# Up projections of two gated layers by a seven-product block scheme

## What was changed

For each gate and up tile, the two output tiles (gate, up) and two halves of the input width form a 2 x 2 block matrix, and the two halves of the input width with even and odd token tiles form another. Their product is computed with seven block products of two slices each in place of eight. The partial products stay in three PSUM banks and are accumulated on; ScalarE copies three intermediate sums out, VectorE makes three additions and the two multiplications. GpSimd forms the weight sums (`sums`), ScalarE and GpSimd split them; VectorE and GpSimd form the activation sums once a layer. The first two tiles of M and F, and E, stay as before. Blocks are now 4, 2, 4, 4 (M) and 3, 4, 4 (F). The two first token tiles are staged and multiplied in two parts, all tiles but the last ("early") and the last ("late"), with the last unit's fourth product between. The loops of the up phases are unrolled.

```diff
-    blocks = [Block("M", 0, 6, False), Block("M", 6, 4, False), Block("M", 10, 4, True),
-              Block("F", 0, 6, False), Block("F", 6, 5, True),
+    blocks = [Block("M", 0, 4, False), Block("M", 4, 2, False), Block("M", 6, 4, False), Block("M", 10, 4, True),
+              Block("F", 0, 3, False), Block("F", 3, 4, False), Block("F", 7, 4, True),
...
+            # GpSimd
+            def sums(layer, tile):
...
+                step(pool.tensor_tensor(rx[s][:, 0, :], w[:, 2, :], w[:, 3, :], ALU.add))
+                step(pool.tensor_tensor(rx[s][:, 1, :], rx[s][:, 0, :], w[:, 0, :], ALU.subtract))
+                pool.tensor_tensor(w[:, 2, :], w[:, 0, :], w[:, 2, :], ALU.subtract).then_inc(S[f"sums{s}"], 1)
+                pool.tensor_tensor(rx[s][:, 2, :], w[:, 1, :], rx[s][:, 1, :], ALU.subtract
+                                   ).then_inc(S[f"sums{s}"], 1)
...
+                for u in b.units:
...
+                    if not first:
+                        lo_up(*freed)
+                    if u.last:
+                        for v in range(2):
+                            stage_lo(b, v, v, "early")
+                    if not first and sevens(*freed):
+                        lo_sums(*freed)
+                    if not first and not u.last:
+                        prepare(*own)
...
+                if b.seven:
+                    for u in range(2):
+                        stage_lo(b, u, u, "late")
...
+                    for p in range(1, NT // 2):
+                        for u in range(2):
+                            stage_lo(b, 2 * p + u, u)
+                        if p == 1 and len(b.units) > 1:
+                            prepare(*own)
+                        if p == 2:
+                            rest_of(*own)
...
+            # ScalarE
+            def unit(b, u):
...
+                copy(gate_even[u.bank][:, :], bank[b0][:, :], "top_done")
...
+                    hi_up(*freed)
...
+                copy(up_odd[u.bank][:, :], bank[b2][:, :], "fifth_done")
...
+                    hi_sums(*freed)
+                if u.last:
...
+                        stage_h(b, v, v, "early")
+                act.wait_ge(S["m6_mm"], u.index + 1)
+                copy(gate_odd[u.bank][:, :], bank[b0][:, :], "second_done")
+                act.wait_ge(S["c11_done"], u.index + 1)
+                act.activation(gate_even[u.bank][:, :], gate_even[u.bank][:, :], ACT.Silu).then_inc(S["g11_done"], 1)
+                if u.at % 2 == 0:
+                    hi_down(b, u.at // 2)
+                act.wait_ge(S["c12_done"], u.index + 1)
+                act.activation(gate_odd[u.bank][:, :], gate_odd[u.bank][:, :], ACT.Silu).then_inc(S["g12_done"], 1)
+                if u.last:
+                    for v in range(2):
+                        stage_h(b, v, v, "late")
...
+            # VectorE
+            def unit(b, u):
...
+                dve.tensor_tensor(even[:, :], even[:, :], bank[b1][:, :], ALU.add).then_inc(S["c11_done"], 1)
+                if u.at % 2 == 0:
+                    lo_down(b, u.at // 2)
...
+                dve.tensor_tensor(odd[:, :], odd[:, :], bank[b2][:, :], ALU.add).then_inc(S["c12_done"], 1)
...
+                dve.tensor_tensor(up[:, :], up[:, :], bank[b0][:, :], ALU.add).then_inc(S["c22_done"], 1)
...
+                dve.tensor_tensor(of_h(u, 1), of_row(odd), of_row(up), ALU.mult).then_inc(S["odd_done"], 1)
...
+                dve.tensor_tensor(of_h(u, 0), of_row(even), of_bank(b0), ALU.mult).then_inc(S["even_done"], 1)
...
+            # TensorE
+            def seven(u, number):
...
+                out, fresh, weights, moving = {
+                    1: (b0, True, lambda k: w_in(0, k), lambda k: tokens(k, 0)),
+                    2: (b1, True, lambda k: w_in(0, 2 + k), lambda k: tokens(2 + k, 0)),
+                    3: (b2, False, lambda k: w_sum(2, k), lambda k: tokens(2 + k, 1)),
+                    4: (b0, False, lambda k: w_in(1, 2 + k), lambda k: tokens(k, 1)),
+                    5: (b2, True, lambda k: w_sum(0, k), lambda k: x_sum(0, k)),
+                    6: (b0, False, lambda k: w_sum(1, k), lambda k: x_sum(1, k)),
+                    7: (b0, False, lambda k: w_in(1, k), lambda k: x_sum(2, k))}[number]
+                for k in range(2):
+                    ins = mm3(of_bank(out), *weights(k), *moving(k), fresh and k == 0, k == 1, not fresh)
+                ins.then_inc(S[f"m{number}_mm"], 1)
...
+            def fourth(b, u):
+
+                pe.wait_ge(S["c22_done"], u.index + 1)
...
+                seven(u, 4)
...
+            def unit(b, u, former):
...
+                seven(u, 1)
+                if former is not None:
+                    fourth(b, former)
...
+                seven(u, 5)
...
+                seven(u, 2)
+                pe.wait_ge(S["top_done"], u.index + 1)
...
+                seven(u, 6)
+                pe.wait_ge(S["fifth_done"], u.index + 1)
+                seven(u, 3)
+                pe.wait_ge(S["second_done"], u.index + 1)
...
+                seven(u, 7)
...
+                if b.seven:
+                    down(b, 0, 0, "early")
+                    fourth(b, former)
+                    down(b, 1, 1, "early")
+                    for u in range(2):
+                        down(b, u, u, "late")
```

More of the change, by code:

```diff
@@ L88, in plan @@
     for i, b in enumerate(blocks):
-        b.group1 = b.group0 + 2 * b.tiles
-        b.next_up = next((n for n in blocks[i + 1:] if not n.attention), None)
+        b.group1 = b.group0 + 2 * b.straight
         before = blocks[i - 1] if i else ssd
@@ L95, in plan, with use, down_use, heir @@
         b.fresh = b.pending is not None
-    return blocks
+    return blocks, units
+TILES = {"M": 14, "F": 11, "E": 8}
+PIECES = 5
+BANKS = ((0, 1, 2), (4, 5, 3))
+def use(layer, tile):
+    slot = tile % 2
+    count = (PIECES + 1 - slot) // 2
+    for other in "MFE":
+        if other == layer:
+            return count + tile // 2
+        count += (TILES[other] + 1 - slot) // 2
+def down_use(blocks, b, p):
+    return 1 + sum(len(o.pairs) for o in blocks[:blocks.index(b)]) + p
+def heir(layer, tile):
+    if tile + 2 < TILES[layer]:
+        return layer, tile + 2
+    if layer == "E":
+        return None
+    other = "F" if layer == "M" else "E"
+    return other, tile % 2 if (tile + 2 - TILES[layer]) % 2 != tile % 2 else tile + 2 - TILES[layer]
+def sevens(layer, tile):
+    return layer in "MF" and tile >= 2
+def seven_use(layer, tile):
+    slot = tile % 2
+    return tile // 2 - 1 if layer == "M" else 6 + tile // 2 - 1
 def build_program(nc, t):
-    blocks = plan()
+    blocks, units = plan()
     here = [16512]
@@ L288, in _, with load_up, load_down @@
             load_gain(2, gamma)
[L290 to L306, removed]
+            def load_up(layer, tile):
+                s = tile % 2
+                w = (1 if layer == "E" else 2) * KD * P
+                raw_load(s, use(layer, tile), raw[s][:, 0:w], t["up_" + layer][tile])
+            def load_down(b, p):
+                n = b.pairs[p]
+                raw_load(2, down_use(blocks, b, p), raw[2][:, 0:n * D].rearrange("p (k n) -> p k n", k=n),
+                         t["down_" + b.layer][b.first + 2 * p:b.first + 2 * p + n].rearrange("k p n -> p k n"))
             def load_wout(i):
@@ L314, in _ @@
             load_win(4)
-            for s in range(2):
-                load_up(blocks[0], 0, s)
+            ups = [(layer, tile) for layer in "MFE" for tile in range(TILES[layer])]
+            for layer, tile in ups[:2]:
+                load_up(layer, tile)
+            ahead = 2
             for b in blocks:
[L318 to L330, removed]
+                for p in range(len(b.pairs)):
+                    load_down(b, p)
+                    for layer, tile in ups[ahead:ahead + b.pairs[p]]:
+                        load_up(layer, tile)
+                    ahead += b.pairs[p]
             def store(p, u):
@@ new lines, in third_sum @@
+            def third_sum(b):
+                wait(pool, "xT_lo_done", b.norm0)
+                three, other = quarters(part[2][:, :, :]), quarters(rest[2][:, :, :])
+                pool.tensor_tensor(three, halves(xT_hi, 1, 1).bitcast(F32), halves(xT_hi, 0, 1).bitcast(F32), ALU.subtract)
+                step(pool.tensor_tensor(other, halves(xT_lo, 1, 1).bitcast(F32), halves(xT_lo, 0, 1).bitcast(F32),
+                                        ALU.subtract))
+                pool.tensor_tensor(three, three, other, ALU.add).then_inc(S["xs_sum3"], 1)
@@ L393, in _ @@
             for s in range(2):
-                lo_up(blocks[0], 0, s)
+                lo_up("M", s)
             def decays(c):
@@ L464, in add_shared, with prepare @@
                                    shared[:, bass.ds(tile, 1), :], ALU.add).then_inc(S["both_done"], 1)
[L466 to L487, removed]
+            def prepare(layer, tile):
+                if sevens(layer, tile):
+                    sums(layer, tile)
```

(169 more changed lines are left out.)

474 lines of the change are left out of this document (305 added, 169 removed).

## The program it belongs to

```python
mlp = silu(h2 @ gate_w.T) * (h2 @ up_w.T) @ down_w.T          # M, 512 -> 1792 -> 512
...
up = jnp.einsum('td,fd->tf', xf, W_up)                        # F, 512 -> 1376 -> 512
gate = jax.nn.silu(jnp.einsum('td,fd->tf', xf, W_gate))
h = gate * up
y = jnp.einsum('tf,df->td', h, W_down)
...
h = jax.nn.relu(jnp.einsum('bsh,hi->bsi', hidden_states, up_w)) ** 2   # E, up projection not gated
```

## The kernel as it stood

| what | value |
|---|---|
| time, median of 3 (lowest to highest) | 783.29 us (783.14 to 784.52) |
| the profiled execution: its time, its span | 787.93 us, 786.0 us |
| mean granted TensorE clock | 0.987 |
| busy share PE, PEld | 94%, 73% |
| busy share DVE, ACT, POOL | 44%, 35%, 29% |
| chain of waits: PE, DVE, DMA, issue, ACT, POOL | 75%, 12%, 4%, 4%, 3%, 1% |

### One profiled run, no edit

One profiled execution on the slowest core, in us unless ns is written; L12 is line 12 of the kernel. 1 busy time (PEld: TensorE's weight loads), 2 busy tenths in 40 slices (PEclk: granted clock), 3 DMA queues, 4 the chain that ended last, 5 costly groups with the idle time before them and its releaser, 6 DMA issues.

```text
span 786.0 us, 9768 instructions
## 1 busy us (share of the span) xinstructions
PE 736.1 (94%) x3232; PEld 577.0 (73%) x3232; DVE 344.9 (44%) x780; ACT 276.7 (35%) x485; POOL 225.2 (29%) x156
## 2 busy tenths in 40 slices
PE   3899899998899999999999999999999999999990
PEld 1577645776788888888887888888877876787770
DVE  4755533798511111121128511113117894542577
ACT  2323416663222311221135422321224665324432
POOL 2110033664022540261243022630234201412431
PEclk9999999999999999999999999999999999999996
DMA  7698102000012200120220021200110002101002
GB/s 269 222 257 203 54 1 80 1 2 1 28 56 77 81 0 28 59 74 1 80 75 6 28 80 54 80 1 27 40 54 27 1 0 55 54 1 27 1 27 80
DMA packets 15665, 45.03 MB, mean 57 GB/s; under 512 B 2064, under 2 KB 2064, under 8 KB 14608
## 3 DMA queue, kind: packets, MB, share of 16 engines
q1 hardware_dynamic: 14768, 38.32, 14.6%
q0 software_dynamic: 864, 6.29, 3.9%
HBM read 42.51 MB, written 2.10 MB: 57 GB/s over the span
## 4 chain that ended last, share of the span: by engine, by line
PE 75%; DVE 12%; DMA 4%; issue 4%; ACT 3%; POOL 1%; SPq 0%; DVEq 0%; ACTq 0%; POOLq 0%
PE bank L1270 22%; PE bank L1272 22%; PE bank L1271 22%; PE bank L1367 4%; DMA raw<-in_w_in 3%; PE bank L1279 2%; DVE rt L905 1%; DMA lat_fc<-in_fc 1%; DVE acc L967 1%; DVE xT_lo L915 1%; DVE stat L881 1%; PE bank L1307 1%; PE bank L1315 1%; DVE y L1061 1%; DVE ry L906 1%
## 5 line engine op out<-in xcount | busy, mean ns | idle before, releaser
L1270 PE MATMUL bank<-xT_hi,up_hi 128*128 128x512 f32 x544 | 214.6, 395 | 7.0 <-DVE xT_lo L915 5.5
L1271 PE MATMUL bank<-xT_lo,up_hi 128*128 128x512 f32 x544 | 213.2, 392 | 0.0
L1272 PE MATMUL bank<-xT_hi,up_lo 128*128 128x512 f32 x544 | 212.9, 391 | 0.0
L365 POOL TENSOR_TENSOR up_lo<-raw,up_hi 128x1024 fp32r<-128x1024 f32 (+1 forms) x35 | 74.7, 2137 | 267.9 <-ACT up_hi L504 267.6
L1111 DVE TENSOR_TENSOR hT<-sg,bank 128x512 f32 (+1 forms) x66 | 45.2, 688 | 228.5 <-PE bank L1272 206.4
L455 POOL TENSOR_TENSOR st_lo<-hT,st_hi 128x512 fp32r<-128x512 f32 (+2 forms) x56 | 83.7, 1500 | 154.9 <-ACT st_hi L697 154.9
L1270 PEld LDWEIGHTS bank<-xT_hi,up_hi 128*128 128x128 f32 x544 | 102.8, 189 | 31.1 <-DVE xT_lo L915 4.9
L1272 PEld LDWEIGHTS bank<-xT_hi,up_lo 128*128 128x128 f32 x544 | 103.0, 189 | 21.5
L1271 PEld LDWEIGHTS bank<-xT_lo,up_hi 128*128 128x128 f32 x544 | 102.8, 189 | 21.6 <-issue 0.2
L678 ACT ACTIVATE sg<-bank 128x512 f32<-128x512 f32 x66 | 39.3, 596 | 191.4 <-PE bank L1272 191.4
L1270 PE MATMUL bank<-wd_hi,st_hi 128*128 128x512 f32 x264 | 103.5, 392 | 0.6 <-POOL st_lo L455 0.4
(11 more groups left out here) (162 smaller groups left out, 850.2 us busy)
## 6 DMA issues: line engine op xcount, KB each, us to landing
raw<-in_up_M SPq DMA_DIRECT2D x14, 512.0 KB, 3.4
wps<-in_wp POOLq DMA_DIRECT2D x6, 1024.0 KB, 11.4
raw<-in_up_F SPq DMA_DIRECT2D x11, 512.0 KB, 3.3
raw<-in_down_M SPq DMA_DIRECT2D x7, 512.0 KB, 3.4
raw<-in_w_in SPq DMA_DIRECT2D x5, 512.0 KB, 7.4
raw<-in_down_F SPq DMA_DIRECT2D x5, 512.0 KB, 3.5
xres<-in_x SPq DMA_DIRECT2D x4, 512.0 KB, 7.9
wps<-in_wp SPq DMA_DIRECT2D x1, 2048.0 KB, 9.9
```

The lines of the kernel that those rows point to most:

```text
L365: pool.tensor_tensor(dst, src, hi.bitcast(F32), ALU.subtract).then_inc(S[f"w_lo{slot}"], 1)
L1270: pe.matmul(out, s_hi, m_hi, start=first, stop=False)
L1271: pe.matmul(out, s_hi, m_lo, start=False, stop=False)
L1272: return pe.matmul(out, s_lo, m_hi, start=False, stop=last)
```

## Expected

TensorE was taken to set the time, busy for 200.00 of 200.00 us. 783.3 less 28.7 for removed products plus 39 of new waits gave 793.6; as some waits hide one another, 790 us was forecast, range 778 to 800.

## On the chip

Run time went up by 7.4%.

| what | before | after |
|---|---|---|
| time, median of 5 (lowest to highest) | 783.31 us (783.14 to 785.33) | 843.00 us (838.76 to 843.06) |
| ratio to before, 95% interval | | 1.074 (1.072 to 1.077) |
| the profiled execution: its time, its span | 787.93 us, 786.0 us | 838.76 us, 837.0 us |

The change makes the kernel 59.7 us slower; 790 us had been forecast, 778 to 800. Here is the page of the kernel after: busy time of each engine with its share of the span, then the granted clock of TensorE in 40 slices.

What follows compares the result with a forecast made beforehand.

Steps and rivals of the forecast that it cites:

- That TensorE sets the time and that six of 48 matmuls a tile go, 28.7 us: Gate and up tiles: TensorE never waits, so 21 tiles with 42 matmuls in place of 48 save 28.7 us.
- A sum of VectorE behind a split of down weights delays the fourth product, ten times 1.1 us, 11 us: Units splitting down weights: VectorE's chain takes about 5.2 us, TensorE covers 4.1; 1.1 us late ten times, 11 us lost.
- GpSimd's splitting in the down phases, 15 us: Down phases: 4.2 us of GpSimd splitting between stagings of token tiles 5 and 6 makes TensorE wait, about 15 us in all.
- Late staging of token tile 2, 1.4 us in each of seven blocks, 9 us: Token tile 2 staged after the late last tile; one short group covers 1.9 us of staging: about 1.4 us per block, 9 us.
- Sums of the activations at the two openings and the short blocks' late stagings add some 4 us: Openings of M and F and short blocks: activation sums and late stagings together cost some 4 us.
- The strongest way to the other side, 767 us, that this work fits behind TensorE's queue: GpSimd's and VectorE's work hides behind TensorE's queue, leaving about 12 us of waits, near 767 us; chance of faster 0.24.
- Block sizes: Down phases: GpSimd's splitting costs some 2 us of waiting in a usual block, 5 us in the two-tile one.

## Afterwards

### Why the prediction was wrong

The main cause of the slowdown is the elementwise work that the scheme brings to VectorE and GpSimd, in two places where TensorE has to wait for it: at the openings of the layers M and F (their first up phases, where the sums of the activations are made), and in the down phases. Below, the excess of a stretch is how much longer it lasted in the trace than its matmuls would take back to back (0.227 us each). With the splitting of weights and their sums moved behind the staging in the down phases alone, the kernel took 823.85 us, 19.2 us less than the change's 843.0; with the activation sums at the openings narrowed to 8 of 128 tokens alone it took 823.64 us, 19.4 us less. With both, and with VectorE's split of the down weights moved behind the sum that the fourth product needs, it took 794.37 us, so that three edits account for 48.6 us. The saved products pay back 28.6 us.

- **That TensorE sets the time and that six of 48 matmuls a tile go, 28.7 us: right.** TensorE has 126 instructions fewer. With the three edits an up phase of four tiles runs without a gap in 36.7 us (162 matmuls), and took 43.5 us (192) before; six of the 30 come back in the down phase.
- **A sum of VectorE behind a split of down weights delays the fourth product, ten times 1.1 us, 11 us: right.** The trace shows ten such waits, 7.9 us together; with the split moved behind the sum they are gone, and 10.0 us of the gain of the three edits are left for this one.
- **GpSimd's splitting in the down phases, 15 us: right in kind, too small.** Moving it behind the staging gave 19.2 us. What the sum lacked is that it also holds up VectorE: a layer-norm step on two elements took 2.33 us beside GpSimd's split, against 0.16 us for the like ones around it. In the last block of M TensorE waited 3.9 us for that norm, and the excess fell from 8.4 to 1.8 us when the split was moved.
- **Late staging of token tile 2, 1.4 us in each of seven blocks, 9 us: its mechanism right.** With the splitting moved, 1.9 us of excess are left in each four-tile block but the last of F, with a wait of 1.6 us for this staging. In all the down phases have 42 us more excess than before, where the prediction had 24 us and a part of its last 4: its second shortfall. No run took the late staging away by itself.
- **"Sums of the activations at the two openings and the short blocks' late stagings add some 4 us": this is the step that failed.** The openings of M and F alone have 30.6 us more excess than before, and narrowing the sums took 19.1 us of it away. The prediction gave no working for its 4 us, and only durations that the engines have alone. In the trace an operation of VectorE with two operands in SBUF and an operation of GpSimd there run one at a time: 1.22 and 2.39 us became 3.4 and 3.4. So an opening has 33 us of such work nearly in a row, against 28.6 us of TensorE. That sum alone would explain some 4 us of each opening's 15; the rest comes as TensorE waits for single results in the order of that work, up to 4.2 us at a time, and as its clock falls behind such a wait (some 7 us more than before in the two openings, below). Moving the third sum from GpSimd to VectorE, the faster of the two, took off 6.7 us. Letting GpSimd wait for VectorE brought VectorE's sums back to 1.22 us and did not change the time clearly. How much would be left if the engines did not block each other, with the work the same, no run shows.
- **The strongest way to the other side, 767 us, that this work fits behind TensorE's queue:** it did not. It does so in the up phases behind the openings, where with VectorE's down-weight split out of the way no excess is left.
- **Block sizes:** the prediction took 5 us for the two-tile block with GpSimd's work in it and treated the three-tile block as a usual one. The kernel before with these block sizes alone took 794.10 us, 9.9 us more, 3.4 us of it in the two-tile block and 5.6 in the three-tile block. Part of that is the same wait that moving the splitting takes away, so the two are not to be added.

Of the 88 us lost (59.7 + 28.6) the three edits account for 48.6. The other 40, what the short blocks cost among them, are open: in the run with the three edits 30 us of excess stand in the down phases and 12 us at the openings, where the kernel before had 5.8 us in all, and no run took them apart further.

The lock between the engines is in the Trainium skill: "SBUF — State Buffer", section "Who interferes with whom", says that a VectorE instruction with two inputs in SBUF contends with GpSimd's reads, and that whoever comes second is blocked for the other's whole instruction. The trace agrees: 64 elements took 2.21 us beside a GpSimd split and 0.23 us beside a GpSimd operation of 64 elements. The same section leaves out instructions with at most one input in SBUF, outside the modes that use both ports. The trace agrees for a product with one operand in PSUM: it took 0.67 us at 230.22 us, in the midst of a GpSimd split, and 0.69 us elsewhere. But a single operand alone is no safe sign: a `tensor_scalar` of VectorE on two elements took 2.31 us at 644.10 us, beside a GpSimd split of 2.39 us, and 0.17 us elsewhere. The trace doesn't tell in which mode it ran. The prediction's durations of GpSimd and VectorE were means of rows in which the two hardly met.

### What to carry to other kernels

When a scheme trades products for additions, price the additions where they fall, and add up VectorE's and GpSimd's two-operand work in SBUF as if one engine did it: such work was here 33 us in a stretch where TensorE had 28.6. That sum is a lower bound; each opening lost about 15 us more than before. In the order of an engine that serves two purposes, what TensorE needs next goes first: moving GpSimd's splitting from ahead of the staging to behind it saved 19.2 us. And count what shorter blocks cost: the blocks of two and three tiles alone took 9.9 us, a third of the 28.6 us that the saved products give.

### What the runs showed of the hardware

- Even tiny operations of VectorE wait out a whole GpSimd instruction: 2 elements 2.33 us in place of 0.16, 64 elements 2.21 us in place of 0.23. And the turns are even: with both busy, each operation of either takes nearly the sum of the two alone (3.3 to 3.4 us for 1.22 and 2.39).
- TensorE's granted clock fell at the openings: 0.69 from 220 to 230 us, where TensorE stood still for 4.2 us up to 226.0. The matmuls of 512 columns behind it started 0.43 us apart in place of 0.227, the lower level (1.2 GHz). In the two openings a little over 40 matmuls ran so, some 8.5 us more than at the upper level; in M's opening in the kernel before it was nine, 1.7 us. A line of the windows (busy time of PE, PEld, DVE, ACT and POOL, then the granted clock, the DMA share and GB/s) and two of TensorE's timeline (start, duration):

```profile
220.00:230.00 10.00, 4.67 (x14) 2.95 (x12) 10.00 (x5) 4.17 (x5) 8.13 (x4) 0.69 0.30 105
```

```profile
226.57 0.63 PE L1584 MATMUL bank<-xT_lo,up_hi 128*128 128x512 f32 x1
227.00 0.63 PE L1585 MATMUL bank<-xT_hi,up_lo 128*128 128x512 f32 x1
```
